# Exponentials over two PSUM banks at a time, and scores through two banks instead of three

## The diff under test

The eight PSUM banks are dealt out anew: two for scores, four for transposed bins. An exponential takes two neighbouring banks (1024 columns), and the ninth bin one, so a unit has five exponentials. The four banks are two halves that alternate, also from unit to unit. TensorE waits before the first bin of a pair for the exponential two pairs before. A fourth bin is placed among the scores of the next unit (after pieces 2, 4, 6 and 8), and the loop `for k in range(NTB)` in TensorE's step now covers four bins instead of three.

```diff
-NZB, NTB = 3, 3
+NZB, NTB = 2, 4
+PAIRS = 5
-EXPS = 6
-BIN_AFTER = (2, 4, 6)
+EXPS = 3
+BIN_AFTER = (2, 4, 6, 8)
             def exps(g, u, lo, hi, first=False):
-                for k in range(lo, hi):
-                    act.wait_ge(t_ready, unit(g, u) * NB + (k + 1))
-
-                    if k == 0 and not first:
+                for m in range(lo, hi):
+                    k, n = 2 * m, min(2, NB - 2 * m)
+                    bank = T0 + 2 * ((u + m) % 2)
+                    act.wait_ge(t_ready, unit(g, u) * NB + (k + n))
+
+                    if m == 0 and not first:
                         act.wait_ge(pv_done, unit(g, u) - 1)
-                    nc.scalar.activation(PT[:, u % 2, k, :], PS[:, T0 + k % NTB, :], ACT.Exp,
+                    nc.scalar.activation(PT[:, u % 2, k:k + n, :], PS[:, bank:bank + n, :], ACT.Exp,
                                          scale=-SIGMA).then_inc(p_ready, 1)
...
             def transposed(g, u, k, first=False):
-                bank = T0 + k % NTB
+                m = k // 2
+                bank = T0 + 2 * ((u + m) % 2) + k % 2
                 if k == 0:
                     pe.wait_ge(sq_ready, unit(g, u) + 1)
-                if not (first and k < NTB):
-                    pe.wait_ge(p_ready, unit(g, u) * NB + (k + 1 - NTB))
+                if k % 2 == 0 and not (first and k < NTB):
+                    pe.wait_ge(p_ready, unit(g, u) * PAIRS + m - 1)
...
-                pe.wait_ge(p_ready, (unit(g, u) + 1) * NB)
+                pe.wait_ge(p_ready, (unit(g, u) + 1) * PAIRS)
```

More of the change, by code:

```diff
@@ L456, in act_step @@
                 if not begin:
-                    exps(*prev(g, h)[0], EXPS, NB, first=first)
+                    exps(*prev(g, h)[0], EXPS, PAIRS, first=first)
                 if not end:
@@ L462, in act_step @@
                 if not begin:
-                    exps(*prev(g, h)[1], 0, NB, first=first)
+                    exps(*prev(g, h)[1], 0, PAIRS, first=first)
                 if last and not end:
```

## What the kernel has to compute

```python
tq, sq = _expmap0_split(q)          # cosh and sinh of the Minkowski norm
tk, sk = _expmap0_split(k)
neg_inner = tq @ tk.T - sq @ sk.T
dist = arccosh(maximum(neg_inner, 1 + 1e-7))
scores = where(causal, -dist ** 2 / sqrt(D), -inf)
y = (softmax(scores) * spike_mask) @ v
x = x + (y @ W_out + b_out)
x = x + ffn(layernorm(x))           # silu(gate) * up, down; int weights scaled by 1/127
```

## Where the time went without the edit

| | |
|---|---|
| time, median of 3 runs | 785.48 us (784.08 to 788.32) |
| profiled execution, its span | 786.3 us |
| TensorE busy | 624.4 us (79%) |
| VectorE busy | 641.4 us (82%) |
| ScalarE busy | 626.7 us (80%) |
| exponentials (L420), 288 of 128x512 | 163.6 us, 602 ns each |
| transposes (L862), 1152 of 128x128 | 202.7 us |
| clamps (L620), 384 | 195.1 us |

### One profiled run, no edit

How to read it: one execution, slowest core, us unless ns; L and a number is a source line. 1 busy time by engine, 2 the same in 40 slices (tenths; PEclk the granted TensorE clock), 3 DMA queues, 4 the chain that set the end, 5 groups by cost and what they waited for, 6 DMA issues and landing times.

```text
span 786.3 us, 10640 instructions
## 1 busy us (share of the span) xinstructions
PE 624.4 (79%) x3513; PEld 360.5 (46%) x3513; DVE 641.4 (82%) x1161; ACT 626.7 (80%) x482; POOL 120.5 (15%) x75
## 2 busy tenths in 40 slices
PE   2636565978897979888889797979788979868997
PEld 1322223544553536354545363636354535455674
DVE  5887998798979697989896969798989796975152
ACT  2223988799979799999997979999999797983631
POOL 2025005000100030103000301020103010304000
PEclk9856556789869799798986979979898697987999
DMA  4004330000000000000000000000000000000000
GB/s 111 0 0 51 84 107 28 14 14 14 14 15 14 14 15 13 14 13 13 13 13 13 13 10 17 9 18 12 15 13 13 0 1 0 1 1 1 1 25 30
DMA packets 13561, 15.08 MB, mean 19 GB/s; under 512 B 2400, under 2 KB 7904, under 8 KB 13536
## 3 DMA queue, kind: packets, MB, share of 16 engines
q1 hardware_dynamic: 12528, 14.23, 7.0%
q10 hardware_dynamic: 1008, 0.53, 0.3%
HBM read 9.50 MB, written 4.19 MB: 17 GB/s over the span
## 4 chain that ended last, share of the span: by engine, by line
PE 41%; ACT 26%; issue 16%; DVE 15%; DMA 1%; SPq 1%; ACTq 0%; DVEq 0%
PE PS L862 14%; ACT X L410 11%; PE PS L845 7%; ACT Z L411 7%; PE PS L870 6%; DVE Z L620 4%; PE PS L886 4%; DVE Z L633 3%; ACT PT L420 3%; PE PS L848 2%; ACT Z L406 2%; ACT L410 2%; ACT L449 1%; PE PS L928 1%; PE PS L939 1%
## 5 line engine op out<-in xcount | busy, mean ns | idle before, releaser
L620 DVE TENSOR_SCALAR_CACHE_REDUCE Z<-PS 128x512 f32<-128x512 f32 (+3 forms) x384 | 195.1, 554 | 67.1 <-PE PS L848 61.8
L862 PE MATMUL PS<-ident,Z 128*128 128x128 f32 x1152 | 202.7, 305 | 43.1 <-ACT PT L420 43.1
L420 ACT ACTIVATE PT<-PS 128x512 f32<-128x512 f32 x288 | 163.6, 602 | 67.8 <-PE PS L870 61.7
L862 PEld LDWEIGHTS PS<-ident,Z 128*128 128x128 f32 x1152 | 157.0, 159 | 81.3 <-ACT PT L420 42.8
L629 DVE TENSOR_TENSOR Z<-Z,X 128x4616 f32<-128x4616 f32 x32 | 178.6, 5588 | 0.0
L845 PE MATMUL PS<-Ks,Qs 64*128 64x512 bf16 (+3 forms) x384 | 147.8, 415 | 25.9 <-DVE Z L620 21.4
L633 DVE TENSOR_TENSOR Z<-Z 128x4616 f32<-128x4616 f32 x32 | 158.6, 4960 | 0.0
L311 POOL TENSOR_TENSOR Dg<-nident,Z 128x1024 bf16<-128x1024 f32 x32 | 70.0, 2188 | 534.4 <-DVE Z L633 534.4
L886 PE MATMUL PS<-PT,Vg 128*18 128x512 f32 (+7 forms) x768 | 110.3, 615 | 42.1 <-DVE yS L640 42.1
L410 ACT ACTIVATE X<-Z,mhalf 128x4616 f32<-128x4616 f32 x32 | 132.3, 4136 | 12.8 <-DVE Z L624 12.6
L411 ACT ACTIVATE Z<-Z,phalf 128x4616 f32<-128x4616 f32 x32 | 132.1, 4128 | 0.0
(11 more groups left out here) (131 smaller groups left out, 358.3 us busy)
## 6 DMA issues: line engine op xcount, KB each, us to landing
Qs<-qk_parts SPq DMA_DIRECT2D x56, 48.0 KB
Ks<-qk_parts SPq DMA_DIRECT2D x56, 48.0 KB
qk_parts<-Z SPq DMA_DIRECT2D x6, 256.0 KB, 3.9
qk_parts<-PT SPq DMA_DIRECT2D x6, 256.0 KB, 3.2
xres<-in_L_attn_x SPq DMA_DIRECT2D x4, 256.0 KB, 5.6
out<-X SPq DMA_DIRECT2D x4, 256.0 KB, 2.3
Qs<-qk_parts SPq DMA_DIRECT2D x28, 32.0 KB
Ks<-qk_parts SPq DMA_DIRECT2D x28, 32.0 KB
```

The lines of the kernel that those rows point to most:

```text
L420: nc.scalar.activation(PT[:, u % 2, k, :], PS[:, T0 + k % NTB, :], ACT.Exp, scale=-SIGMA).then_inc(p_ready, 1)
L620: nc.vector.tensor_scalar(Z[:, u, own:own + w], PS[:, Z0 + i % NZB, 0:w], ONE_EPS, None, ALU.max, ALU.min, accum_out=Z[:, u, col:col + 1]) ...
L862: mm(PS[:, bank, o:o + P], Z[:, u, OFF[t] + jt * P:OFF[t] + (jt + 1) * P], ident[:], is_transpose=True, start=(o == 0), stop=True, skip_gr ...
```

## Expected

The prediction took the attention loop to be a ring of ScalarE, VectorE and TensorE, each waiting for the others. Its terms, +12 - 10 + 5, gave about +7 us: 792 us, range 776 to 812.

## Measured

Slower: a run takes 9.3% more time than it did.

| | before | after |
|---|---|---|
| median | 785.48 us | 858.78 us (853.35 to 859.36, 3 runs) |
| ratio | | 1.093 (1.085 to 1.101) |
| span of the profiled execution, granted clock | 786.3 us, 0.822 | 857.0 us, 0.786 |

The page of the kernel after has these lines; the first three answer to the earlier trace rows and are read in the same way.

What follows compares the result with a forecast made beforehand.

Steps and rivals of the forecast that it cites:

- TensorE's 0.65 us for a transposed bin: Attention loop, TensorE: a fourth bin filled among the scores takes 0.65 us from the tail of each of 16 half-groups.
- the price of the pairs: Tail of a half-group: last pair consumed only after both banks are in, ninth bin waits; +0.3 us a half-group, +5 us.
- The third score bank: Scores and clamps: losing this bank costs 0.6 to 1.0 us a unit, 20 to 30 us over 32 units, about half hidden.
- The fourth bin among the scores: Tail where TensorE waits for clamps: filling a fourth bank of transposes earlier saves about 10 us over 16 half-groups.
- The saving on ScalarE: Exponentials: a pair takes about 1.03 us where two took 1.2; with overlap, some 0.05 us saved a pair.
- The strongest way to the other side: Transpose tail: ScalarE's waits shorten by a microsecond a half-group, clamp stalls stay hidden, 772 us; faster by over 0.5% had 0.24.

## Afterwards

### Why the prediction was wrong

The forecast was 792 us, 7 us slower, with a range up to 812; measured were 858.8 us. The direction was right and the size was off by a factor of ten.

**The main cause, which the prediction did not have, is TensorE's clock.** In every half-group (the loop's step of two units) behind the first, TensorE stood idle for about 1.9 us ahead of the second unit's first transposed bin (one PSUM bank of transposed distances), where before it had mostly been 1.18 us. Behind that its clock fell from 2.4 to 1.2 GHz nearly until the transposes were over: the stretch took 15.9 to 16.0 us at a mean clock of 0.57, every time, where 10.3 us do at full clock. Two parts of the change feed the idle time. The bin waits for an exponential that stands behind a 4 us logarithm; it did so before, but an exponential over two banks gives them back 1.07 us after its start, one over a single bank 0.64 us. And with two score banks TensorE stops in every second half-group one score earlier, for a clamp.

Three measurements show it. Putting 18 matmuls whose result nobody reads into the gap, with the release left where it was, took the kernel from 858.8 to 819.4 us, with the stretch at 10.32 us and a clock of 1.00; so 39 us come back by the clock without any earlier release. Moving the one exponential ahead of the logarithm (four pairs there for three) and leaving all else took it to 805.2 us, 53.5 of the 73.3 us lost. Part of that was not the change's doing, as the kernel before waited behind the logarithm, too. And two score banks as the only change cost 40 us, with idle times of 1.1 to 2.0 us at the same place. These amounts overlap and do not add up to the 73 us; what each part of the change costs by itself stays open.

**The step that failed: TensorE's 0.65 us for a transposed bin, taken at full clock everywhere.** The prediction priced all terms from one half-group with TensorE at 2.4 GHz. The kernel before stood at the edge: in two of five half-groups that stretch ran at mean clocks of 0.57 and 0.63, 15.2 and 13.9 us for 9.8, and filling its gap of 1.18 us ahead of the same bin made it 29 to 32 us faster (756.5 us). The row with the granted clock was on the page of the profile, and was not used. The Trainium skill, page "TensorE: Matmul & The Clock Gate", section "HAM oscillation — how this bites in real kernels", describes a kernel whose TensorE waits for data in each tile and is slowed again each time. The trace of the kernel after agrees in that: behind its wait, here for PSUM banks, the clock falls in every half-group, to 0.50.

**A second step that failed: the price of the pairs, put at 0.3 us a half-group in the tail.** The prediction looked for it at the last bin, whose exponential has to wait for both banks, and passed over the first: which exponential releases the banks of the next unit, and what runs ahead of it on ScalarE. There the wider exponential gives its banks back 0.43 us later, and it was that wait behind which the clock fell.

**The third score bank, priced at 0.6 to 1.0 us a unit with about half of it hidden.** The direct cost was larger: the clamps of a unit without transposes in between took 7.3 to 7.6 us for 6.1, so 1.2 to 1.5 us more. And with two score banks as the only change the kernel took 828.6 us, 40 us more, with the clock lower in most half-groups as well. How the 40 us divide between stalled clamps and the clock stays open: matmuls in the gap did not hold the clock in that kernel (809.0 us, half-groups at 0.70 to 0.91).

**The fourth bin among the scores, counted as 10 us saved.** No run isolates it. Two score banks with four rotating banks of bins and narrow exponentials took 803.9 us, against 828.6 with three banks of bins; but the release of the first bin moved, too.

**The saving on ScalarE, counted as 0.05 us a pair.** ScalarE's busy time fell from 626.7 to 608.3 us, some 0.15 us a pair, where the forecast's figure makes 6 to 7 us in all. The Trainium skill, page "ScalarE: Activation LUTs", section "What ACT_TABLE_LOAD costs", gives each instruction a fixed part besides its columns, of which a part overlaps. The trace agrees: 602 ns for 512 columns, about 1.02 us for 1024. The saving is off the path, as ScalarE waits for bins.

**The strongest way to the other side, 772 us by shorter waits of ScalarE in the tail of transposes,** did not come: those waits grew, to 2.96, 3.68 and 1.43 us in one half-group where a half-group of the kernel before at full clock had 0.35 us, since the tail ran at half clock.

### What to carry to other kernels

When buffers are regrouped, ask for each producer which consumer instruction now frees its first buffer, and what long instruction stands ahead of that one in the consumer's queue; here one place in the order was worth 53.5 us, part of which the kernel before could have gained already. When TensorE is near the critical path, read the granted clock stage by stage before pricing: if some rounds of a loop already run at half clock, 0.7 us more of idle time (1.18 to 1.91 us here) can come with all of them there, and it is then paid at 5 to 6 us a round.

### What had not been expected of the hardware

The clock can be lost and kept by very little. Behind the same idle time of 1.18 us in the kernel before, the next stretch ran at 1.00 in one half-group (9.83 us) and at 0.57 in the next (15.15 us):

```profile
378.58:388.41 9.83, 9.65 (x62) 6.21 (x63) 8.42 (x24) 9.27 (x11) 0.00 (x0) 1.00 0.06 16
415.92:431.07 15.15, 15.15 (x63) 8.91 (x63) 9.98 (x20) 9.38 (x11) 0.00 (x0) 0.57 0.06 15
```

So the length of this one gap does not decide alone. With four pairs ahead of the logarithm, one half-group had only 0.46 us of idle time there, and its stretch still took 15.8 us at 0.57.

And ten matmuls whose result nobody reads, 0.72 us of work in that gap, made the kernel before 3.5% faster.
